# One load of x, transposed on chip, bias rows spread by products, and paired turns in a four-layer conditioned block on eight cores

## What was changed

The transposed load is gone: X is loaded once, in two halves, the first in the place in the queue that the transposed half had. TensorE transposes the halves into PSUM, and VectorE and ScalarE make the high and low parts from there. The rows bu and out_b are loaded as single rows into one partition and spread over the partitions by products with ones, beside the three conditioning rows; ScalarE copies five rows where it copied three. Token tile 1 does both halves of its up products before the sum of the down weights, the conditioning products and a generator piece. In the attention one T unit turns two pairs of heads and has one copy; there are three of them within the groups in place of six, and one in place of two ahead of the groups. The copy of a group's output comes one exponential earlier, and from exponential 36 on ScalarE does a step's units after the next exponential.

```diff
-BESIDE = 34
-LAST_GROUP = BESIDE + 2 * 16 + 6
+BESIDE = 33
+LAST_GROUP = BESIDE + 2 * 16 + 4
...
-    return (n - BESIDE + 2) % 3 if n < LAST_GROUP else 2
+    return (n - BESIDE + 1) % 3 if n < LAST_GROUP else 2
...
-    for g, s, p in ((0, 7, 2), (0, 11, 3), (1, 3, 4), (1, 13, 5), (2, 1, 6), (2, 7, 7)):
+    for g, s, p in ((0, 7, 2), (1, 3, 4), (2, 3, 6)):
...
-        steps[n // 8][2 * (n % 8) + 1] += maxima(p, c, q)
+        steps[n // 8][2 * (n % 8) + 1 + (n == 10)] += maxima(p, c, q)
...
-            load_xt(0)
+            load_x(0)
             for s in range(4):
                 sp.dma_start(RAW[:, s, :, :], upT[:, :, UPCOL[s]:UPCOL[s] + W]).then_inc(ld_up[s], 16)
-                if s == 1:
-                    load_x(0)
...
+            for n, t_ in enumerate((bu, outb)):
+                sp.dma_start(ROWS[0:1, D * n:D * n + D], t_).then_inc(ld_brow, 16)
             for d in range(2 * PIECES):
                 load_gen(d)
                 if d == 2:
-                    load_xt(1)
-                if d == 3:
                     load_x(1)
...
-                    for t_, s_ in ((buB, bu), (outbB, outb)):
-                        sp.dma_start(t_[:, :], s_.partition_broadcast(P).rearrange("p a n -> p (a n)")).then_inc(ld_rows, 16)
...
+            act.wait_ge(scale_ready, 1)
+            act.wait_ge(xt_mm, KD)
+            nc.scalar.activation(HH[0][:, 1, :], PS[:, XT_BANKS[0][1], :], ACT.Copy,
+                                 scale=VEC[:, 1:2]).then_inc(hh_made, 1)
             up_halves(0)
...
-                        nc.scalar.activation(QS[:, p, :], PS[:, unit_bank(unit[0]), 0:OWN],
-                                             ACT.Copy).then_inc(s1_read[unit_bank(unit[0])], 1)
+                        nc.scalar.activation(QS[:, p:p + 2, :], PS[:, unit_bank(unit[0]), :]
+                                             .rearrange("p (a n) -> p a n", a=2), ACT.Copy).then_inc(s1_read[unit_bank(unit[0])], 1)
...
-                    if s == 4 and g >= 1:
+                    if s == 3 and g >= 1:
                         out_copy(g - 1)
-                    if e + 1 < 16 * GRP:
+                    if e + 1 < LATE_EXPS:
                         units(steps[(e + 1) // 16][(e + 1) % 16])
+                    if e - 1 >= LATE_EXPS:
+                        units(steps[(e - 1) // 16][(e - 1) % 16])
...
+            def turn_x(c):
+
+                pe.wait_ge(ld_x[c], 16)
+                if c == 0:
+                    pe.wait_ge(consts_made, 1)
+                else:
+                    pe.wait_ge(down_ready, 1)
+                    pe.wait_ge(bc_read, 5)
+                    pe.wait_ge(vec_ready, 1)
+                for k in range(KD):
+                    for i in range(4):
+                        mm = nc.tensor.transpose(PS[:, XT_BANKS[c][k], P * i:P * i + P],
+                                                 X[:, 4 * c + i, P * k:P * k + P], identF[:, :])
+                    mm.then_inc(xt_mm, 1)
+
             def condition_rows():
 
+                pe.wait_ge(ld_brow, 32)
+                for n, bank in enumerate((7, 4)):
+                    nc.tensor.matmul(PS[:, bank, D:2 * D], ones[0:1, :], ROWS[0:1, D * n:D * n + D], start=True, stop=True)
...
                 if d == 0:
                     pe.wait_ge(cond2_made, 2)
+                    pe.wait_ge(bc_read, 5)
...
+            turn_x(0)
             for t in range(6):
                 up(t, 0)
+                if t != 1:
+                    generate_next(GEN_AT[t][0])
+                up(t, 1)
                 if t == 1:
                     sum_down()
                     condition_rows()
-                generate_next(GEN_AT[t][0])
-                up(t, 1)
-                if t == 1:
                     condition(range(2, 10)).then_inc(vec_mm, 1)
+                    generate_next(GEN_AT[t][0])
+                if t == 2:
+                    turn_x(1)
```

More of the change, by code:

```diff
@@ L67 @@
 X2_BANK = 1
+XT_BANKS = ((6, 7), (3, 5))
 TURN5_BANKS = (4, 6)
 LAG = 3
-BESIDE = 34
-LAST_GROUP = BESIDE + 2 * 16 + 6
+BESIDE = 33
+LAST_GROUP = BESIDE + 2 * 16 + 4
 LATE_EXPS = 36
@@ L112, in attention_plan @@
     front.insert(3, maxima(2, 0, 0) + maxima(2, 0, 1))
-    front += [turned(0) + turned(1), maxima(3, 0, 0) + maxima(3, 0, 1), maxima(2, 1) + maxima(2, 2),
+    front += [turned(0), maxima(3, 0, 0) + maxima(3, 0, 1), maxima(2, 1) + maxima(2, 2),
               maxima(3, 1) + maxima(3, 2)]
@@ L175, in build @@
         QTS = at("QTS", [P, 2, FT, P], BF16, hid_r + 12 * KB)
-        XTR = at("XTR", [P, NC, KD, W], F32, xh_r)
+        ROWS = at("ROWS", [1, 2 * D], F32, xh_r)
         HH = [at(f"HH{c}", [P, KD, W], F32R, xh_r + 8 * KB * (c + 1)) for c in range(NC)]
@@ L264, in build @@
         ld_x = [sem(f"ld_x{i}") for i in range(NC)]
-        ld_xt = [sem(f"ld_xt{i}") for i in range(NC)]
+        xt_mm, ld_brow, hh_made = sem("xt_mm"), sem("ld_brow"), sem("hh_made")
         ld_up = [sem(f"ld_up{i}") for i in range(4)]
@@ L307, in _ @@
         def _(sp):
-            def load_xt(c):
-                sp.dma_start(XTR[:, c, :, :], xT[:, :, c * W:(c + 1) * W]).then_inc(ld_xt[c], 16)
             def load_x(c):
@@ L406, in _ @@
             nc.gpsimd.memset(KT[:, 0:4, :, RANK + 1:SLOT].bitcast(F32), 0.0).then_inc(kt_ones, 1)
-            gp.wait_ge(ld_rows, 48)
-            gp.wait_ge(bc_read, 3)
+            gp.wait_ge(bc_read, 5)
             nc.gpsimd.tensor_tensor(abF[:, :], alphaF[:, :], outbB[:, :], ALU.mult)
@@ L485, in relu @@
                 if u == 0:
-                    act.wait_ge(ld_rows, 48)
+                    act.wait_ge(ld_rows, 16)
                 src = PS[:, L1_BANKS[u][0], 0:width[u]]
@@ L572, in _ @@
                     act.wait_ge(bc_mm, 1)
-                    for n, t_ in enumerate((alphaA, alphaF, l3add)):
-                        nc.scalar.activation(t_[:, :], PS[:, 6 + n // 2, D * (n % 2):D * (n % 2) + D],
-                                             ACT.Copy).then_inc(bc_read, 1)
+                    for t_, bank, half in ((alphaA, 6, 0), (alphaF, 6, 1), (l3add, 7, 0), (buB, 7, 1), (outbB, 4, 1)):
+                        nc.scalar.activation(t_[:, :], PS[:, bank, D * half:D * half + D], ACT.Copy).then_inc(bc_read, 1)
                 gelu(t, 1)
@@ L711, in split_xt @@
             def split_xt(c):
-                dve.wait_ge(ld_xt[c], 16)
                 for k in range(KD):
-                    link(nc.vector.tensor_scalar(HH[c][:, k, :], XTR[:, c, k, :], VEC[:, k:k + 1], None, ALU.mult))
-                    last = nc.vector.scalar_tensor_tensor(HL[c][:, k, :], XTR[:, c, k, :], VEC[:, k:k + 1],
+                    dve.wait_ge(xt_mm, KD * c + k + 1)
+                    src = PS[:, XT_BANKS[c][k], :]
+                    if (c, k) == (0, 1):
+                        dve.wait_ge(hh_made, 1)
+                    else:
+                        link(nc.vector.tensor_scalar(HH[c][:, k, :], src, VEC[:, k:k + 1], None, ALU.mult))
+                    last = nc.vector.scalar_tensor_tensor(HL[c][:, k, :], src, VEC[:, k:k + 1],
                                                           HH[c][:, k, :], ALU.mult, ALU.subtract)
@@ L1051, in turn_quantised @@
                 else:
-                    pe.wait_ge(consts_made, 1)
-                    pe.wait_ge(bc_read, 3)
+                    pe.wait_ge(bc_read, 5)
                 for f in range(FT):
@@ L1213, in units @@
                     if kind == "T":
[L1214 to L1217, removed]
+                        pe.wait_ge(neg_made, p + 2)
+                        for a in range(2):
+                            for i in range(OT):
+                                heads = slice(2 * (p + a), 2 * (p + a) + 2)
+                                src = QT[:, i, heads, :].rearrange("p h e -> p (h e)").bitcast(F32)
+                                col = OWN * a + P * i
+                                mm = nc.tensor.transpose(PS[:, bank, col:col + P], src, identF[:, :])
                     elif kind == "W":
@@ L1368, in _ @@
                     p = 2 * g + h // 2
-                    if s in (0, 2):
+                    if s == 0:
                         t = turned_at["T", p]
```

## The computation

```python
# L0: conditioned norm, gated up, 8-bit activations, ternary down
h = x * ((cond @ norm_w.T + 1.0)[:, None, :] * rsqrt(mean(x * x) + EPS))
val, gate = split(h @ up_w.T, 2)
h = val * gelu(gate, approximate=False)
x = act_quant(h) @ weight_quant(down_w).T + x
# L1: adapter whose weights are generated from the condition
Wd_b = Wd + ((cond @ Wdd.T + bdd) * 0.1).reshape(B, BN, D)
Wu_b = Wu + ((cond @ Wdu.T + bdu) * 0.1).reshape(B, D, BN)
x = x + einsum('bln,bdn->bld', relu(einsum('bld,bnd->bln', x, Wd_b) + bd), Wu_b) + bu
# L2: attention of 16 heads of 16, then a gated feed-forward
x = x + a_alpha * attention(ada_rmsnorm(x, cond), W_q, W_k, W_v, W_o)
x = x + f_alpha * (swiglu(ada_rmsnorm(x, cond)) @ out_w.T + out_b)
# L3: norm over channels, plus tanh(cond @ lin_w.T + lin_b)
out = (x - mean) * rsqrt(var + EPS) * weight + bias + tanh_row
return out * weight + bias
```

## The kernel as it stood

| what | value |
|---|---|
| time, median of 3 runs | 226.99 us (225.48 to 227.19) |
| the profiled execution | 225.91 us |
| span of its slowest core (core 1; all cores 218.3 to 223.9) | 223.9 us |
| mean granted clock, core 1 / core 0 | 0.973 / 0.991 |
| TensorE busy | 196.8 us (88%) |
| VectorE busy | 135.6 us (61%) |
| ScalarE busy | 106.2 us (47%) |
| GpSimd busy | 56.7 us (25%) |
| read from memory | 27.92 MB |
| chain of waits, by engine | TensorE 59%, VectorE 19%, DMA 8%, ScalarE 5% |

### Profiler output for the unedited kernel

How to read it: one execution, slowest core, us unless ns; L and a number is a source line. 1 busy time by engine, 2 the same in 40 slices (tenths; PEclk the granted TensorE clock), 3 DMA queues, 4 the chain that set the end, 5 groups by cost and what they waited for, 6 DMA issues and landing times.

```text
span 223.9 us, 3918 instructions; the slowest of 8 cores (218.3 to 223.9 us)
## 1 busy us (share of the span) xinstructions
PE 196.8 (88%) x1531; PEld 140.7 (63%) x1531; DVE 135.6 (61%) x267; ACT 106.2 (47%) x217; POOL 56.7 (25%) x59
## 2 busy tenths in 40 slices
PE   6578799999999999998898996888989888889990
PEld 6455557667666776776696664664554444569990
DVE  2445866249629293599566988987897000155544
ACT  2066413142323144167486558496786899432210
POOL 1010000002101040562051550069999200010003
PEclk9999958899999999999999999999999999999998
DMA  3999999998779999000000493000000000000001
GB/s 82 232 244 293 266 353 271 293 305 288 212 205 317 335 322 365 11 0 0 0 3 1 80 382 152 0 0 0 3 1 3 3 0 3 0 0 3 0 0 47
DMA packets 7937, 28.42 MB, mean 127 GB/s; under 512 B 1008, under 2 KB 2480, under 8 KB 5616
## 3 DMA queue, kind: packets, MB, share of 16 engines
q1 hardware_dynamic: 7920, 28.19, 41.3%
HBM read 27.92 MB, written 0.26 MB: 126 GB/s over the span
## 4 chain that ended last, share of the span: by engine, by line
PE 59%; DVE 19%; DMA 8%; ACT 5%; SPq 4%; issue 2%; POOL 1%; POOLq 0%; DVEq 0%
PE PS L1024 15%; DVE NM L909 9%; DMA ring<-in_genT 8%; PE PS L985 8%; PE PS L1043 7%; PE PS L1264 5%; PE PS L1433 5%; PE PS L1196 5%; PE PS L1065 3%; ACT PT L658 3%; PE PS L1389 2%; SPq L328 2%; PE PS L1161 2%; PE PS L1055 1%; DVE st L819 1%
## 5 line engine op out<-in xcount | busy, mean ns | idle before, releaser
L909 DVE TENSOR_REDUCE NM<-PS 128x1 f32<-128x512 f32 (+1 forms) x64 | 40.5, 684 | 5.8 <-PE PS L1196 5.3
L658 ACT ACTIVATE PT<-PS 128x512 f32<-128x512 f32 x64 | 33.7, 615 | 5.6 <-PE PS L1264 5.1
L554 ACT ACTIVATE HID<-PS,st 128x512 f32<-128x512 f32 x16 | 11.0, 686 | 36.5 <-PE PS L1024 32.4
L1024 PE MATMUL PS<-upH,HH 128*128 128x512 f32 x64 | 23.2, 446 | 4.9 <-ACT upH L546 4.9
L813 DVE SCALAR_TENSOR_TENSOR HID<-PS,st,HID 128x512 f32<-128x512 f32 x16 | 12.0, 748 | 22.1 <-PE PS L1024 22.1
L377 POOL TENSOR_SCALAR st<-st 128x4 f32<-128x4 f32 (+2 forms) x8 | 1.5, 192 | 85.6 <-ACT junk L471 27.5
L1024 PE MATMUL PS<-upH,HL 128*128 128x512 f32 x64 | 21.3, 416 | 0.0
L1264 PE MATMUL PS<-PT,VS 128*32 128x256 f32 x256 | 18.4, 387 | 3.2 <-ACT OTS L644 2.1
L1024 PE MATMUL PS<-upL,HH 128*128 128x512 f32 x64 | 21.0, 410 | 0.0
L1196 PE MATMUL PS<-KS,QS 64*128 64x256 f32 (+1 forms) x96 | 15.7, 374 | 5.4 <-DVE NM L909 4.4
L1024 PEld LDWEIGHTS PS<-upH,HH 128*128 128x128 f32 x64 | 11.8, 206 | 10.6 <-issue 8.9
(11 more groups left out here) (198 smaller groups left out, 399.2 us busy)
## 6 DMA issues: line engine op xcount, KB each, us to landing
ring<-in_genT SPq DMA_DIRECT2D x16, 1024.0 KB, 8.3
RAW<-in_upT SPq DMA_DIRECT2D x4, 512.0 KB, 10.7
ghRaw<-in_ghT SPq DMA_DIRECT2D x4, 512.0 KB, 7.5
XTR<-in_xT SPq DMA_DIRECT2D x2, 512.0 KB, 14.3
X<-in_x SPq DMA_DIRECT2D x2, 512.0 KB, 18.5
downRaw<-in_downT SPq DMA_DIRECT2D x1, 1024.0 KB, 15.3
ooRaw<-in_outT SPq DMA_DIRECT2D x1, 1024.0 KB, 10.2
qkvRaw<-in_qkvT SPq DMA_DIRECT2D x1, 768.0 KB, 9.1
```

The costliest lines, as they stand in the source:

```text
L554: nc.scalar.activation(HID[:, t % 2, half * W:(half + 1) * W], PS[:, (2 * u) % 3, :], ACT.Gelu, scale=rs0[:, t:t + 1]).then_inc(gelu_made, 1)
L658: nc.scalar.activation(PT[:, e % PTS, :], PS[:, exp_bank(e), :], ACT.Exp, scale=0.25).then_inc(exp_made, 1)
L909: nc.vector.tensor_reduce(dst, src, AX.X, ALU.max, negate=True).then_inc(s1_read[bank], 1)
L1024: mm = nc.tensor.matmul(PS[:, n % 3, :], (HH, HL)[a][c][:, k, cols], (upH, upL)[b_][:, k, w:w + W], start=(a, b_, k) == (0, 0, 0), stop=(b ...
```

## A guess before measuring

It took TensorE waiting for one data stream to bound the first 45 us, and a fully busy TensorE with DMA at 92% from 60 to 80 us. 227 - 5 (front) - 1 (attention) = 221 us, range 217.0 to 225.0.

## Measured

The edit saved 0.8% of the run time.

The changed kernel took 224.79 us, the median of 20 runs, against 227.14 us for the kernel before beside it. The ratio is 0.992, with a 95% interval of 0.9897 to 0.9943: 0.8% faster, where 2.6% was forecast, and within 1%. Both kernels fall at times into a slower state (up to 244.12 us); the medians take in all 20 runs, the ratio leaves the slow ones out.

A forecast was written before the change was run, and what follows sets the result against it.

The forecast's parts named there:

- the wait that the new order of tile 1 was to fill: Token tile 1: second up half runs while TensorE waits for the ring slot; up to 4.67 us leave the chain.
- The front, forecast at 5 us less: First 45 us, where TensorE waits for data arriving in one stream: 5 us saved.
- the load that left the queue: Front: xT's first half (512 KB) no longer stands ahead of the ring; ring slot estimated 1.7 us earlier.
- the second turn of x: Front: the second eight of sixteen added TensorE transposes lie on the chain, about 1 us.
- What the front added: Before generation: five spread rows copied, two more than before, and sixteen transposes, about 1 us of them on the chain.
- part of the low clock would leave with the wait: First 45 us, granted clock 0.56: part of the low clock leaves the chain with the wait; no separate size.
- The attention, forecast at 1 us less: Attention: one 512-column copy replaces two of 256, three fewer score-bank units, output copies and late turns moved; 1 us saved.
- the stream fed the earlier start: From 60 to 80 us: 1 MB fewer, about 3.5 us of stream, plus the idle share roughly pays for the lead.
- The strongest way to the other side: Front: row copies and conditioning keep TensorE idle, clock low; generation 2 us later, later stage inherits it; 229 us.

## Review

### Why the prediction was wrong

The forecast was 221 us, 6 us less; measured were 2.35 us less (224.79 beside 227.14). The main cause of the shortfall is TensorE's granted clock, which with the change falls in two places. Beside it, the wait that the new order of tile 1 was to fill was hardly there. By the means of the eight cores, in one execution of each kernel, the span went from 221.8 to 220.5 us, 1.3 us less, so 4.7 of the 6 us are missing; the two falls of the clock are 1.8 and 1.6 of them.

In the attention, one turn for two pairs of heads ahead of the groups leaves TensorE idle for 1.27 us in one piece, in a stretch that had short waits already. Behind it the clock fell to 0.50 to 0.70 on five of eight cores. From token tile 2's first up product to the end those needed 183.7 to 184.5 us, the three that kept the clock 182.1, and the cores of the kernel before 182.7 (one of them 184.1). With that one turn back in two pieces and nothing else changed, the clock stayed at 1.00 on all eight cores there, all needed 181.7 us, 1.8 us less than the changed kernel's mean of 183.5, and the kernel took 222.58 us instead of 224.79 (ratios to the kernel before 0.982 and 0.992; the intervals, 0.973 to 0.9906 and 0.9897 to 0.9943, just overlap, and it is the eight cores' traces that decide). Over all the programs that were run, the clock fell there on 11 of 24 cores with the turn in one piece, and on none of 40 with it in two.

In the front, the clock falls behind the small conditioning products: from the sum of the down weights to tile 2 it took 8.0 us on the one core that kept its clock and 9.4 or 10.9 on the others, 9.6 in the mean, so 1.6 us more. The two together are 3.4 us of the 4.7. The first is shown by the turn in two pieces. Of the second, one run took a part away (with the bias rows loaded as before four of eight cores kept the clock; with them, in the same order, 3 of 32 did), and for the rest it is read from the traces.

The direction was right. Both terms of the sum failed, the front by far the most.

- **The front, forecast at 5 us less.** The step that failed is the wait: half of tile 1's up products was to run in time that TensorE spent waiting for the ring, so that up to 4.67 us would leave the chain. The chain before shows a load of 18.52 us ahead of the generator, but on that core TensorE had other work until shortly before it landed, and idled 0.08 us for it. Between the two halves it was idle for 1.55 us there and for 0 to 0.78 us on the other seven cores. The 4.67 us were besides those of a core with a low clock; on the others the same twelve products took about 3.0 us.
- **What did shorten the front is the load that left the queue,** which the prediction put at 1.7 us: the first ring slot landed at a mean of 27.3 us instead of 29.8 and the last up columns at 17.5 instead of 20.5, and tile 1's up products started 2.7 us earlier. With the old order of tile 1 put back, so that the same 36 up products stand ahead of it as before, the sum of the down weights started 2.7 us earlier too (25.2 us instead of 27.9). At tile 2's first up product 1.9 us of that were left in the mean (37.0 us instead of 38.9), 0.7 us on the latest core; run alone, the front's part was worth 1.0 us of time (225.86 beside 226.86), with the 0.87 us of the second turn of x in it.
- **What the front added was priced too low.** The prediction counted two copies more and 1 us of transposes. Measured, the first up product starts 2.0 us later (13.4 us instead of 11.4 in the mean), and the bias rows put 1.05 us on the chain. The new order does pay against these additions: with the old order of tile 1 and all else as changed, TensorE waited 1.67 us for the five copies on all eight cores, and the kernel took 228.92 us, more than before.
- **That part of the low clock would leave with the wait** was wrong: it moved to the products behind the conditioning, where only one core of eight had lost its clock before and seven did after. With the bias rows loaded as before and the turn in two pieces, four of eight cores kept the clock in the front, and the kernel took 221.44 us against 227.64, a ratio of 0.973 (0.9665 to 0.98). That is about the gain that was forecast, for a kernel without the bias rows' products and without the merged turn.
- **The attention, forecast at 1 us less.** The gain is there: the attention's part saves 1.4 to 1.5 us on the cores that keep the clock (which of its pieces saves it was not tried apart). What was left out is that a merged unit waits for the later of its two inputs, and that the clock can fall behind that idle time. The attention's part alone took 226.24 us beside 226.86, a ratio of 0.998 (0.9934 to 1.0031).
- **What held:** the second turn of x cost 0.87 us (forecast 1), and the stream fed the earlier start: from 60 to 80 us TensorE was still busy all the time, with the DMA engines at 79% instead of 92%.
- **The strongest way to the other side** was generation kept back by the five copies and the conditioning, a low clock there, and a later stage that inherits it, for 229 us. Generation did start 2.1 us later (a mean of 32.1 us instead of 30.1), and the clock was low, but TensorE did not idle for the copies, as the conditioning products cover them in the new order, and the later stage did not inherit the delay. The time of 229 us came only with the old order of tile 1, at 228.92.

The Trainium skill's page "TensorE: Matmul & The Clock Gate" says in its first part, on the clock gate, that the engine's default is the throttled state and that its own activity releases it, with levels of 1.2 and 2.4 GHz. The traces agree on the two levels: twelve transposes took 2.75 us at a granted clock of 0.50 and 1.46 us at 1.00. The same page, in "A second HAM failure mode: psum-queue depth-cycling", tells of a kernel whose short idle times between groups of products make the clock swing between the two levels. The trace agrees in kind: the idle times here were 0.3, 0.5 and 1.27 us, and the clock fell on five cores of eight.

Two things stay open. That the idle time lets the clock fall, and not another trait of the merged turn, is read from the place where it falls; why the same wait of 1.27 us halves the clock on five cores and leaves it on three was not settled. Nor was all of the later first up product. The first up columns landed at a mean of 10.4 us, hardly later than before (10.1), but ScalarE began to convert them only at 12.2 us (10.2 before), behind its copy of the turned x; on the two latest cores it still waited for the columns (to 13.98 us on the slowest). Leaving out the products of ones ahead of the first turn of x brought the first up product 0.6 us forward but tile 2 only 0.2 us (36.2 instead of 36.4 us).

### What to carry to other kernels

Before two small pieces of work are merged, ask what the engine does while it waits for the later input. On TensorE a wait can be priced twice, by its length and by the clock behind it, and the second can be the larger: an idle piece that grew from 0.99 to 1.27 us cost five of eight cores up to 2.4 us here. A load on the chain of waits is not yet a wait: before its time is counted as room for other work, read from the engine's timeline how long it was idle (here 0.08 us for a load of 18.52 us). On several cores, take a duration from the median core and check the granted clock beside it before it goes into a sum; a gain on the mean core counts only as far as the slowest core shares it. Small products can still cost the clock where the engine never waits.

### What the runs showed of the hardware that was not expected

A TensorE that is never idle in the windows can still lose its clock: on core 6 of the changed kernel it is busy 5.00 of 5.00 us from 35 to 40 us, just after the conditioning products (two or 256 columns wide, on 1 or 64 partitions), and the granted clock is 0.50. The cost came in steps: with the bias rows the stretch from the sum to tile 2 took 8.0, 9.4 to 9.5 or 10.9 us on each of 32 cores, and without them 6.9 or 8.3 us on eight, with nothing in between. The same waits ahead of the merged turn, equal within 0.02 us, cost the clock on some cores of an execution and not on others. And the first up columns, the same 512 KB in every run, landed between 7.8 and 12.5 us on the eight cores before, without any difference in their program; the last ones landed between 17.7 and 23.6 us.
